# A third buffer for the block maximum, and a new order in the last NOT half block

## What was changed

The ring of buffers for the block maximum grows from two to three; the third is the tile `halves`, which was idle during the NOT stage after the first block's turns (GpSimd waits once for the turn that reads it). A gather then waits for the maximum three back, not two back. In the last NOT half block, GpSimd asks for the first-slot and second-slot rows ahead of most gathers for the maximum, VectorE takes the second-slot tiles after products 1 to 4 (before: 2 to 5), ahead of the maxima of the same step, the maxima are spread anew over the steps, and SP issues the fourth first-slot turn ahead of a weight store and load, and the second weight slice after all four second-slot turns.

```diff
+SEEN_RING = 3
+SEEN_IN = [len(range(q, SEEN, SEEN_RING)) for q in range(SEEN_RING)]
+LAST_FIRST = [(0,), (1,), (2,), (), (3,), (), (4,), (5,)]
+LAST_SECOND = [(6,), (), (), (7,), (8,), (9, 10), (11, 12), (13, 14, 15)]
...
-SECOND_AT = (2, 3, 4, 5)
+SECOND_AT = (1, 2, 3, 4)
...
-        seen = [rows[:, 1, :], side_row]
+        seen = [rows[:, 1, :], side_row, halves[:, :].bitcast(fp32)]
...
-            for t in range(RT - 1):
+            for t in range(RT):
                 turn_next(last, 1, t)
             job_store(last, 2)
             job_load(last, 3)
-            turn_next(last, 1, RT - 1)
             sp.wait_ge(job_stored, 16 * (1 + KT))
             first_slice(0)
             for t in range(RT):
                 turn(not_halves[t], turned_not[t], R0_AND - RT + t, 1, t)
-                if t == 1:
-                    first_slice(1)
+            first_slice(1)
...
+            hold(turned_not[2], 16)
...
-                        hold(seen_done, i * SEEN + max(n, 1))
-                        gather(seen[n % 2], table, ALL_ROWS - 1,
-                               stage[:, 0, t, C_ALL + f:C_ALL + f + 1]).then_inc(seen_in[n % 2], 16)
+                        hold(seen_done, i * SEEN + max(n - 1, 1))
+                        gather(seen[n % SEEN_RING], table, ALL_ROWS - 1,
+                               stage[:, 0, t, C_ALL + f:C_ALL + f + 1]).then_inc(seen_in[n % SEEN_RING], 16)
...
                     next_rows(0)
-                    look(5)
-                    next_rows(1)
-                    look(6)
-                    next_rows(2)
                     if last and j == 1:
+                        next_rows(1)
+                        look(5)
+                        next_rows(2)
                         next_rows(3)
+                        look(6)
                         for s in range(2):
                             hold(t_stored[s], 16 * (1 + NOTS * RT // 2))
-                        look(7)
-                        first_fresh(0)
-                        first_fresh(1)
-                        look(8)
-                        first_fresh(2)
-                        first_fresh(3)
+                        for t in range(RT):
+                            first_fresh(t)
+                    else:
+                        look(5)
+                        next_rows(1)
+                        look(6)
+                        next_rows(2)
...
-                            for k in SEEN_SECOND[n]:
-                                see(i, j * (SEEN // NOTS) + k)
-                            if n == (2 if final else 0):
-                                job_max(2 * j + 1)
                             if final and n in SECOND_AT:
                                 t = SECOND_AT.index(n)
                                 take(not_halves[t], not_rows[:, t, :], col(up, U_FIRST), R0_AND - RT + t)
+                            if n == (2 if final else 0):
+                                job_max(2 * j + 1)
+                            for k in (LAST_SECOND if final else SEEN_SECOND)[n]:
+                                see(i, j * (SEEN // NOTS) + k)
```

More of the change, by code:

```diff
@@ L251, in build @@
         not_in = [sem(f"not_in{s}") for s in range(RT)]
-        seen_in = [sem(f"seen_in{s}") for s in range(2)]
+        seen_in = [sem(f"seen_in{s}") for s in range(SEEN_RING)]
         seen_done = sem("seen_done")
@@ L536, in not_block @@
                             look(7 + t)
-                    for k in range(7 + ((RT, 2)[j] if last else 0), SEEN // NOTS):
+                    for k in range(7 + (RT if last and j == 0 else 0), SEEN // NOTS):
                         look(k)
@@ L1227, in see @@
             def see(i, n):
-                dve.wait_ge(seen_in[n % 2], i * (16 * SEEN // 2) + 16 * (n // 2 + 1))
+                q = n % SEEN_RING
+                dve.wait_ge(seen_in[q], i * (16 * SEEN_IN[q]) + 16 * (n // SEEN_RING + 1))
                 largest(col(piece, n % (SEEN // NOTS)) if n % (SEEN // NOTS) < 15 else col(field_run, 1),
-                        seen[n % 2]).then_inc(seen_done, 1)
+                        seen[q]).then_inc(seen_done, 1)
             def part(i, p):
@@ L1283, in not_block @@
                             step(largest(col(rowmax, m), not_rows[:, m, :]), si, per)
-                        for k in SEEN_FIRST[m]:
+                        for k in (LAST_FIRST if final else SEEN_FIRST)[m]:
                             see(i, j * (SEEN // NOTS) + k)
```

## The computation

```python
x_not = jnp.take(field_vectors, not_idx, axis=1)
t = jnp.tanh(jax.nn.relu(x_not @ Wn1 + bn1) @ Wn2 + bn2)
iv = field_vectors.at[:, not_idx, :].set(t)
def pair_fuse(pairs, W1, b1, W2, b2):
    v = jnp.concatenate([jnp.take(iv, pairs[:, 0], axis=1), jnp.take(iv, pairs[:, 1], axis=1)], axis=-1)
    return jax.nn.relu(v @ W1 + b1) @ W2 + b2
and_out = pair_fuse(and_pairs, Wa1, ba1, Wa2, ba2)
or_out = pair_fuse(or_pairs, Wo1, bo1, Wo2, bo2)
sum_res = and_out.sum(axis=1) + or_out.sum(axis=1) + jnp.einsum('bfh,f->bh', iv, remaining)
z = sum_res / count
...
h = jnp.maximum(jnp.concatenate([z, dense_ctx], axis=1) @ W_top1 + b_top1, 0.0)
h = jnp.maximum(h @ W_top2 + b_top2, 0.0)
y = h @ W_top3
```

## Where the time went without the edit

| what | value |
|---|---|
| median of 3 executions | 2179.25 us (2169.46 to 2183.45) |
| the profiled execution's own time | 2180.57 us |
| its span | 2178.8 us |
| TensorE (PE) busy | 2100.4 us, 96% |
| VectorE (DVE) busy | 1020.0 us, 47% |
| GpSimd (POOL) busy | 616.2 us, 28% |
| ScalarE (ACT) busy | 539.6 us, 25% |
| mean DMA rate | 160 GB/s |

### Profiler output for the unedited kernel

One profiled execution on the slowest core, in us unless ns is written; L12 is line 12 of the kernel. 1 busy time (PEld: TensorE's weight loads), 2 busy tenths in 40 slices (PEclk: granted clock), 3 DMA queues, 4 the chain that ended last, 5 costly groups with the idle time before them and its releaser, 6 DMA issues.

```text
span 2178.8 us, 26260 instructions
## 1 busy us (share of the span) xinstructions
PE 2100.4 (96%) x9264; PEld 942.3 (43%) x9264; DVE 1020.0 (47%) x1298; ACT 539.6 (25%) x637; POOL 616.2 (28%) x585
## 2 busy tenths in 40 slices
PE   7999999898999994999999999999999999999999
PEld 3454444343444441444444444444444444344443
DVE  8646746656566555456455545645641201212112
ACT  1653313223223131221132122122211111121111
POOL 0013323223232332543454254345421100101101
PEclk9989999999999997999999999999999999999999
DMA  8347697675875898764377467447854623515315
GB/s 330 103 159 222 196 249 209 196 212 184 269 205 185 272 248 227 208 136 117 108 149 154 81 145 164 87 125 162 234 196 122 125 69 64 119 39 106 97 34 91
DMA packets 413652, 348.46 MB, mean 160 GB/s; under 512 B 358856, under 2 KB 359112, under 8 KB 405532
## 3 DMA queue, kind: packets, MB, share of 16 engines
q1 hardware_dynamic: 332060, 168.74, 34.1%
q0 software_dynamic: 76032, 155.34, 24.2%
q10 hardware_dynamic: 5504, 23.63, 2.8%
HBM read 339.05 MB, written 50.42 MB: 179 GB/s over the span
## 4 chain that ended last, share of the span: by engine, by line
PE 65%; DMA 17%; DVE 9%; issue 6%; ACT 1%; POOL 0%; DVEq 0%; POOLq 0%; SPq 0%; ACTq 0%
PE mm L619 58%; DMA side<-in_table,stage 10%; DMA rows<-in_table,stage 5%; PE mm L629 5%; DVE piece L1109 3%; PE tl L761 1%; DVE part_max L1109 1%; DVE few L1109 1%; PE tl L755 1%; DMA Wt<-t_rows,stage 1%; DVE X L1272 1%; DMA X<-Wt 1%; DVE Hb L1225 1%; DMA X<-in_w2ta 0%; PE tl L766 0%
## 5 line engine op out<-in xcount | busy, mean ns | idle before, releaser
L619 PE MATMUL mm<-X,W 128*128 128x512 f16 x6144 | 1342.7, 382 | 48.6 <-DMA X<-Wt 29.4
L619 PEld LDWEIGHTS mm<-X,W 128*128 128x128 f16 x6144 | 603.0, 98 | 787.5 <-issue 49.4
L619 PE MATMUL mm<-W,Hb 128*128 128x512 f16 x1536 | 333.5, 380 | 5.5 <-ACT acc L884 4.3
L442 POOL DMA_INDIRECT rows<-in_table,stage x160 | 171.6, 1073 | 532.7 <-DVE X L1189 143.8
L1225 DVE TENSOR_TENSOR Hb<-tmp,Hb 128x512 f16<-128x512 f32 x128 | 88.3, 691 | 353.5 <-ACT tmp L955 312.3
L619 PEld LDWEIGHTS mm<-W,Hb 128*128 128x128 f16 x1536 | 149.9, 98 | 187.8 <-ACT acc L884 5.5
L442 POOL DMA_INDIRECT side<-in_table,stage x128 | 138.8, 1084 | 213.8 <-DVE piece L1109 183.2
L619 PE MATMUL mm<-Hb,Fw 128*128 128x512 f16 x768 | 169.2, 380 | 0.2 <-DVE Hb L1406 0.2
L1109 DVE TENSOR_REDUCE piece<-side 128x1 f32<-128x1024 f32 x56 | 68.2, 1218 | 163.4 <-DMA side<-in_table,stage 163.2
L884 ACT ACTIVATE acc<-mm 128x512 f32<-128x512 f32 x64 | 38.2, 597 | 387.4 <-DVE mm L1313 387.4
L1243 DVE SCALAR_TENSOR_TENSOR Wt<-side,few,Wt 128x1024 f32<-128x1024 f32 x80 | 102.8, 1285 | 45.6 <-DMA side<-in_table,stage 40.4
(11 more groups left out here) (182 smaller groups left out, 1355.7 us busy)
## 6 DMA issues: line engine op xcount, KB each, us to landing
X<-in_pair_w SPq DMA_DIRECT2D x16, 1024.0 KB, 9.7
pair_split<-X SPq DMA_DIRECT2D x16, 1024.0 KB
t_rows<-acc ACTq DMA_DIRECT2D x32, 512.0 KB
W<-pair_split SPq DMA_DIRECT2D x16, 1024.0 KB, 8.5
W<-in_wn SPq DMA_DIRECT2D x2, 4096.0 KB, 18.7
rem_split<-rows SPq DMA_DIRECT2D x12, 512.0 KB, 5.1
X<-in_w2ta SPq DMA_DIRECT2D x8, 512.0 KB, 10.8
X<-in_w2to SPq DMA_DIRECT2D x8, 512.0 KB, 3.3
```

Of the source, the lines that this page charges most:

```text
L442: return pool.indirect_dma_start(dst, None, source, bass.IndirectOffsetOnAxis(ap=index, axis=0), bounds_check=bound, oob_is_err=False)
L619: last = pe.matmul(bank, a(pa), b(pb), start=(n == 0), stop=(n == 3 * len(pairs) - 1))
```

## Expected

TensorE, busy 96% of the span, was taken to set the end, so only its idle time could be won. The terms summed as 14 + 24 - 9 = 29 us, so 2150 us, range 2134 to 2172.

## Measured

New time over old: 1.0088, so slower.

The change made the kernel slower: a median of 2198.0 us (2188.2 to 2204.3, four executions) against 2179.4 us, ratio 1.0088 with a 95% interval of 1.0045 to 1.0131. The profiled execution, the fastest of the four, took 2188.19 us (span 2186.4 us; before 2180.57 and 2178.8). The traces are therefore 7.6 us apart where the medians are 18.6 us apart.

What follows compares the result with a forecast made beforehand.

Steps and rivals of the forecast that it cites:

- 14 us to be won by the third buffer: NOT loop: of 20.9 us TensorE waits in ten late evictions behind the block maximum, earlier gathers win 14 us.
- the split by 826 us, the turn's landing at 838, 24 us won: Before the first AND group: fourth second-slot tile split at 826, turned by 838; gap of 29.4 us becomes 5, 24 won.
- 9 us given back in the AND stage: AND stage: Pool begins only 6 to 10 us earlier, TensorE 24 us earlier outruns the eighth pair turn, losing 9 us.
- The other side: Loop: three gathers in flight slow turns and stores, five 3 us waits for turned rows, 2194 us; slower had chance 0.05.
- within 1%: Whole kernel: time within 1% of before, chance 0.29, beside 0.66 for faster by over 1% and 0.05 for slower.

## Afterwards

### Why the prediction was wrong

**Main cause.** The kernel became slower because the DMA transposes (turns) of the NOT loop and GpSimd's gathers now overlap so that both land late. With the change the median turn between 250 and 715 us landed 18.2 us after its issue, before 10.6; the gather that VectorE waited for in one half block landed 22.9 us after it was asked for (459.4 to 482.3 us), before 14.2 (459.8 to 474.0). VectorE, which works in program order, stood up to 23.6 us for a gathered tile of the block maximum; the bias behind it and TensorE's bank came late, and the second products of the last NOT half block began at 810.5 us, 19.3 us later than before. The test: with the change kept and the gathers of blocks 0 to 2 moved behind the turns (the maxima from the eighth of each half block on, and the next half block's rows), the turns landed in 10.4 us, the same products began at 783.4 us, and the kernel took 2161.2 us, 0.9934 of the kernel before, where the change alone took 1.0088.

**The loop: 14 us to be won by the third buffer.** This step failed, in sign. The prediction said that other work of GpSimd holds some gathers and that the transfers are busy already, and took off a third of the gain for it; it did not ask what a gather in flight runs beside. TensorE's waits for the tanh rose from 20.9 to 29.2 us, which is 8.3 of the 19.3 us lost; 7.9 us more are idle time behind the loop's two jumps, which the prediction has no term for and no run here explains. Both parts that act in all half blocks are enough alone: the third buffer with the old orders took 1.0104 of the time before, and two buffers with the new orders 1.0109. The buffer does what was said of it once the gathers are clear of the turns: there TensorE waited 5.1 us for the tanh in the loop, 15.8 us less than before, though 5.6 us without a releaser remained, and the loop ended 7.8 us earlier than before. With two buffers, the old orders and the same late gathers it waited 35.2 us.

**Only the maxima to blame, or only the number of gathers?** Neither. With the maxima from the eighth on held until the turns had landed, and the next half block's rows still gathered beside them, the turns took 29 to 35 us and the kernel 1.0173 of before. One such stretch had 3.15 MB of gathers beside its three turns and took 30.3 us; the kernel before had the same 3.15 MB beside three turns and took 18.8 us. So how they overlap counts, and not the number alone; in the kernel that became faster, the rows of the next half block moved as well.

**The last half block: the split by 826 us, the turn's landing at 838, 24 us won.** The first half of this step was right: the fourth second-slot tile was split 35.6 us after the half block's second products began (846.1 against 810.5 us); the prediction had 35 (826 against 791.2). The turn behind it was sized at some 12 us (826 to 838), from the median of turns, and took 23.2 us, until 869.3. So the gap fell from 29.4 to 17.3 us, not to 5. With the last half block as in the change, the gap was 5.0 us (the turn 8.1 us) when the loop's gathers went behind the turns, 1.4 us when only the maxima were held, and 9.8 us with two buffers. So 5 us was within reach, and the term rests on a landing time that varies from run to run; what made the difference within the last half block was not tested by itself.

**9 us given back in the AND stage.** GpSimd was to begin that stage 6 to 10 us earlier than at 868.8 us; it began at 885.2, 16.4 us later, as the loop was 19.3 us late. The mechanism was right: the eighth pair turn was issued 71 us after GpSimd's start, before and with the change, and TensorE lost more the further it started ahead of GpSimd. It lost nothing at a lead of 6.6 us (before), 1.4 us at 15.8 (the change), 8.6 at 21.1 (only the maxima held), 11.1 at 24.0 (the gathers behind the turns), and 15.0 at 36.7 (two buffers and the new orders; 8.8 of it at that turn, 6.2 ahead of an activation).

**The other side.** The prediction named a way to a slower kernel, three gathers in flight that slow the turns until half blocks wait for turned rows, with 2194 us; a kernel over 1% slower had 0.05, and the measured 0.9% falls under "within 1%", which had 0.29. The first half of that way is what happened. The second half is not: TensorE waited in the loop for the tanh behind late gathers, not for turned rows, and no such wait of 3 us for turned rows stands in the loop's trace. That 2194 is near the measured 2198.0 us is therefore luck. A rate that was already busy in the profile was read as a discount on the gain; it should have been read as a reason to ask when the gain turns into a loss.

**What stays open.** Why the order of the two maxima alone costs 15.6 us in the loop: there the queue of the turns was busy 28.6% of the stretch from 250 to 715 us, as before (29.2%), and what held its turns was not isolated. Which overlap of a turn and a gather makes both late, and what in the DMA engines does it, is not shown by these traces. The run that became faster also asked for two maxima ahead of the next rows, so its gain is not split between the turns and the order among the gathers; and with its order of gathers the kernel before became slower (1.0145) although its turns were quick (9.4 us), so late turns are not the only way to a late loop. Last, each trace is one execution: executions of the kernel before ran from 2162 to 2193 us, a spread as large as the losses read here, and of the 18.6 us between the medians the two traces show 7.6.

### What to carry to other kernels

Before a buffer is added so that transfers start earlier, look up in the timeline what else is on the DMA engines in that stretch, and price those transfers as well, not only the one that is advanced. Where a slow kind of transfer (here the DMA transpose) has a consumer in line, try to let it land first and start the bulk gathers on its semaphore, with enough buffers for the late start: here that took 0.9934 of the time with three buffers and the change's orders, and 1.0145 with two and the old ones. A landing time taken as a median is an estimate for the company that the transfer kept, and has to be taken anew when the change moves that company.

### What the runs showed of the hardware

The same turns and loads kept the DMA engines busy for different times. From 250 to 715 us the queue of the turns (q1) carried 44480 packets and 31.46 MB in four of the kernels. It took 28.6% of the 16 engines' time with two buffers and the new orders, 29.4% with the gathers behind the turns, two buffers and the old orders, and 38.8% with the change. Between 464 and 482 us of the change's trace, while VectorE stood for 22.1 us, both queues were busy and 169 GB/s were moved, where the change's mean from 250 to 715 us was 205 (queue: packets, MB, share of 16 engines):

```profile
DMA packets 3039, 3.05 MB, mean 169 GB/s; under 512 B 2441, under 2 KB 2441, under 8 KB 3039
## 3 DMA queue, kind: packets, MB, share of 16 engines
q1 hardware_dynamic: 2367, 0.60, 61.1%
q0 software_dynamic: 528, 1.93, 43.6%
```

Between 458 and 460 us of the trace before, packets of turns ran with no packet of a gather beside them:

```profile
## 3 DMA queue, kind: packets, MB, share of 16 engines
q1 hardware_dynamic: 2239, 0.57, 127.9%
```

(The share is over 100% since a packet counts whole where it starts, and an engine has more than one under way.) A packet of q1 took a mean of 1.279 x 2 us x 16 / 2239 = 18 ns here, and 0.611 x 18 us x 16 / 2367 = 74 ns in the shared stretch; the queue that started 2239 packets in 2 us alone started 2367 in 18 us. The mean hides two kinds of packet: the middle one took 18 ns in both stretches, and in the shared one every seventh took over 100 ns, the longest 2.9 us. So most packets of a turn ran as fast as alone, and a few were held for long.

Sharing does not always cost this. The three turns of this half block, a weight load ahead of them and 4.57 MB of gathers moved at 203 GB/s in the change (445.2 to 482.4 us); before, with 3.15 MB of gathers (445.8 to 464.6 us), they moved at 335:

```profile
DMA packets 5940, 6.30 MB, mean 335 GB/s; under 512 B 4869, under 2 KB 4869, under 8 KB 5765
```

The Trainium skill, "DMA: Bandwidth & Descriptors", section "Issuing engines are not separate DMA queues", says that transfers started from SP, ScalarE and GpSimd run on the same 16 engines and interleave. The traces agree: SP's turns landed 7.6 us later (18.2 against 10.6 us) when the change moved GpSimd's gathers.
